# Slot attention: scaling, exponential and sum of the second half on ScalarE in steps that bring in new contexts

**Profiler page.** The page is one execution under the profiler, slowest core; times in us unless marked ns, Lnnn a source line. Parts: engine busy times, 40 slices in busy tenths (PEclk is TensorE's granted clock), DMA queues, the critical chain, the costliest instruction groups (busy, mean ns, idle before and its releaser), DMA issues. The chain is left out here.

```text
span 2345.2 us, 52600 instructions
## 1 busy us (share of the span) xinstructions
PE 1991.8 (85%) x21576; PEld 1527.4 (65%) x21576; DVE 1434.0 (61%) x4023; ACT 1005.6 (43%) x1914; POOL 921.9 (39%) x668
## 2 busy tenths in 40 slices
PE   3998999999952333899999999999999998676998
PEld 2998998989942222466666666666666665474665
DVE  4778778787744223566666666666666665444444
ACT  1334344343310111366666666666666665211221
POOL 2768677677601226233443333443333440030000
PEclk7898998999965565799999999999999999767999
DMA  6215061060002114555545555545455540002000
GB/s 175 79 56 170 2 194 33 30 197 2 1 1 91 41 32 115 131 138 142 138 120 122 122 137 142 140 117 123 122 138 142 139 102 2 18 2 61 1 1 19
DMA packets 118800, 207.32 MB, mean 88 GB/s; under 512 B 12672, under 2 KB 77216, under 8 KB 118560
## 3 DMA queue, kind: packets, MB, share of 16 engines
q1 hardware_dynamic: 117536, 201.86, 33.5%
q0 software_dynamic: 1024, 2.10, 0.4%
HBM read 117.82 MB, written 4.26 MB: 52 GB/s over the span
## 5 line engine op out<-in xcount | busy, mean ns | idle before, releaser
L1166 DVE CUSTOM_DVE_ANT_0 ma_masked_scores<-ma_scores,ma_mask_bias 128x512 bf16<-128x512 f32 (+1 forms) x1024 | 558.6, 573 | 345.3 <-PE ma_scores L1087 342.2
L1234 ACT ACTIVATE ma_eT<-ma_scoresT 128x512 f32<-128x512 f32 (+1 forms) x832 | 480.9, 596 | 169.5 <-PE ma_scoresT L1106 147.3
L1106 PEld LDWEIGHTS ma_scoresT<-ma_q_blocks,ma_k_stack 99*128 99x128 bf16 (+1 forms) x3328 | 259.3, 99 | 177.6 <-issue 21.4
L1087 PE MATMUL ma_scores<-ma_k_stack,ma_q_blocks 96*128 96x512 bf16 (+1 forms) x1024 | 338.9, 342 | 11.2 <-DMA ma_k_stack<-ma_k_parts 3.7
L1106 PE MATMUL ma_scoresT<-ma_q_blocks,ma_k_stack 99*128 99x128 bf16 (+1 forms) x3328 | 322.7, 219 | 0.0
L1104 PE MATMUL ma_scoresT<-ma_eyes,ma_mask_bias 128*128 128x512 bf16 (+1 forms) x832 | 316.5, 380 | 0.0
L513 PE MATMUL sa_scores<-sa_qT,sa_ctxT 128*128 128x64 f32 x2496 | 294.9, 280 | 10.2 <-DMA sa_ctxT<-in_ctxT 9.5
L513 PEld LDWEIGHTS sa_scores<-sa_qT,sa_ctxT 128*128 128x128 f32 x2496 | 293.1, 198 | 11.0 <-issue 9.8
L1033 POOL CAST ma_k_parts<-ma_k_rest 128x1601 bf16<-128x1601 f32 x32 | 48.6, 1517 | 554.6 <-DVE ma_k_rest L1156 554.6
L1117 PE MATMUL ma_sums<-ma_eT,ma_v 128*17 128x128 f32 x6656 | 219.4, 274 | 0.0
L1042 POOL TENSOR_SCALAR ma_mask_bias<-ma_mask_raw 128x1601 bf16<-128x1601 int32 x32 | 180.3, 5634 | 65.3 <-PE ma_scoresT L1106 63.1
(11 more groups left out here) (284 smaller groups left out, 3043.7 us busy)
## 6 DMA issues: line engine op xcount, KB each, us to landing
ma_k_stack<-ma_k_parts SPq DMA_DIRECT2D x384, 200.1 KB
sa_ctxT<-in_ctxT SPq DMA_DIRECT2D x32, 800.5 KB, 7.0
ma_ctxT<-in_ctxT SPq DMA_DIRECT2D x32, 800.5 KB
ma_mask_raw<-in_mask SPq DMA_DIRECT2D x64, 400.2 KB, 6.6
sa_pn<-in_ctx SPq DMA_DIRECT2D x32, 768.0 KB
ma_q_stack<-ma_k_stack SPq DMA_DIRECT2D x12, 256.0 KB, 6.0
tm_w<-in_ew SPq DMA_DIRECT2D x24, 128.0 KB, 2.5
cm_wi<-in_wi SPq DMA_DIRECT2D x1, 2048.0 KB, 8.7
```

The source lines that it names most:

```text
L1087: nc.tensor.matmul(S1[r % 2][:, 0:w], Q[k][0:ROWS, 4 * a + j, :], KS[k][0:ROWS, 4 * a + j, o:o + w], start=True, stop=True).then_inc(score ...
L1106: last = nc.tensor.matmul(out[0:h, 128 * j:128 * j + 128], KS[kb][0:ROWS + 3, 4 * av + j, 128 * ch:128 * ch + h], Q[kb][0:ROWS + 3, 4 * av ...
L1166: nc.vector.tensor_tensor_reduce(out=masked[r % 2][:, 0:w], in0=S1[r % 2][:, 0:w], in1=mb[k][:, o:o + w], scale=1.0, scalar=-3e38, op0=ALU ...
L1234: nc.scalar.activation(ET[g % NE][0:h, :], S2[g % 3][0:h, :], ACT.Exp).then_inc(exped, 1)
```

**Timings so far.**

| what | us |
|---|---|
| time, median of 3 runs (lowest to highest) | 2350.3 (2349.22 to 2352.44) |
| the profiled execution: its own time | 2347.0 |
| the profiled execution: its span | 2345.2 |
| window of 46 to 655 us (slot attention): TensorE busy | 572.62 |
| the same: VectorE busy | 471.76 |
| the same: ScalarE busy | 242.51 |
| the same: GpSimd busy | 427.51 |
| granted TensorE clock in that window, as a share of full speed | 0.93 |

**Computes.**

```python
Pn = rmsnorm(P, input_norm_w)
k_proj = Pn @ Wk.T
v_proj = Pn @ Wv.T
for _ in range(3):
    sn = rmsnorm(slots, slot_norm_w)
    q_proj = sn @ Wq.T
    scores = jnp.einsum('bkd,bmd->bkm', q_proj, k_proj) * SCALE
    attn = jax.nn.softmax(scores, axis=-2)
    attn = attn / (jnp.sum(attn, axis=-1, keepdims=True) + EPS)
    updates = jnp.einsum('bkm,bmd->bkd', attn, v_proj)
    slots = gru_cell(updates, slots, gru_wih, gru_whh, gru_bih, gru_bhh)
```

**Modification.** In steps with a `prepare`, the second half (`b` = 1) is scaled, exponentiated and summed over the slots by ScalarE, with one activation for each of its 13 chunks (the row's inverse norm as the activation's scale, the sum by its accumulator output). GpSimd's multiply and VectorE's sum of this half are left out there. The other steps, and the first half of all steps, are as before.

```diff
+        scaled_at, n = {}, 0
+        for s in range(STEPS):
+            for b in range(NB):
+                if b == 0 or not list(prepared_at(s)):
+                    n += 1
+                    scaled_at[s, b] = n
+
...
-                    scale(s, 1)
+                    if (s, 1) in scaled_at:
+                        scale(s, 1)
...
-                    act.wait_ge(scaled, NB * s + b + 1)
+                    act.wait_ge(scaled, scaled_at[s, b])
                     nc.scalar.activation(e[l][b][:, :, :], e[l][b][:, :, :], ACT.Exp).then_inc(exped, 1)
+
+                def scaled_exp(s, b):
+                    l = s % L
+                    act.wait_ge(rstd, turn_of[pair_of(s), b])
+                    act.wait_ge(centred, NB * s + b + 1)
+                    for ch in range(NC_):
+                        last = nc.scalar.activation(e[l][b][:, ch, :], e[l][b][:, ch, :], ACT.Exp, scale=ms[l][b][:, 2, ch:ch + 1],
+                                                    accum_out=col[l][b][:, 0, ch:ch + 1])
+                    last.then_inc(exped, 1)
...
-                        exp(s, 1)
+                        (exp if (s, 1) in scaled_at else scaled_exp)(s, 1)
...
-                    link(nc.vector.tensor_reduce(out=col[l][b][:, 0, :], in_=e[l][b][:, :, :], op=ALU.add, axis=AX.X))
+                    if (s, b) in scaled_at:
+                        link(nc.vector.tensor_reduce(out=col[l][b][:, 0, :], in_=e[l][b][:, :, :], op=ALU.add, axis=AX.X))
```

**Outcome.** Run time went up by 2.6%.

The changed kernel takes 2411.7 us (median of 4 runs, 2405.3 to 2413.1), the kernel before in the same comparison 2349.9 us (median of 4): a ratio of 1.0261, 95% interval 1.0247 to 1.0275, so slower by some 62 us.

The account below looks back on a forecast made before the run. TensorE bounds most steps, but a circle through VectorE bounds the changed ones. 13 x 0.34 us replacing 0.90, less 0.2, ends the exp about 3.3 us later; 16.5 effective steps x 3.2 us is 53 us, giving 2403 us, range 2380 to 2440.

Parts of the forecast that it names:

- GpSimd's multiply: Removed in 18 of 48 steps, 1.58 us: buys about 0.2 us where the exp waited for it, otherwise nothing.
- a circle through ScalarE and VectorE: In changed steps: second half's exp, two Squares, their two 1.89 us reductions, slot update, then next query and scores.
- VectorE's sum of 1.02 us: Removed in 18 steps; buys nothing, since the reduction behind it waits for the Square to 212.14 anyway.
- Each piece: One of 13 added 64-column activations with its sum read out: estimated 0.28 us, allowed 0.34; together 4.4 us replacing 0.90.
- the allowance: Each activation with its read raised from 0.28 to 0.34 us, as a read may wait for its activation to drain.
- effective steps: Of the 18 changed steps, 16.5 counted at 3.2 us each, 53 us in all.
- the contexts' loads: In the first steps these loads were said to absorb some of the exp's delay.
- upper bound: Slow end: 0.50 us for each activation with more TensorE idling, +5.4 us per step, +90 us, trimmed to 2440 us.

Follow-up runs that it names:

- the half-size filling: The changed kernel with 10 unread TensorE matmuls of 128x64 after a step with one prepare, 20 after one with two, half the first form's: 2418.9 us.

**Why the prediction was right.**

The prediction was 2403 us, 2380 to 2440, slower with 95 in 100; the kernel takes 2411.7 us. The main cause of the measured 62 us: in 18 of 48 steps ScalarE finishes the second half's exp late. The 13 short activations with 13 reads of the accumulator take 4.30 us where one long one took 0.79 before the next could start. In steps where that exp had waited for GpSimd's multiply 0.3 us come back, which leaves 3.2 us. Behind the exp stand the Squares of the next contexts, their reductions on VectorE and the next query. The number that shows it: the kernel before, with nothing changed but 3.4 us of useless ScalarE work ahead of that exp in the same 18 steps, took 2410.9 us in place of 2347.9.

- Where the change acts, the pace was said to be set by a circle through ScalarE and VectorE, and not by TensorE's work: right in the main. TensorE's idle time ahead of the next query is 5.1 us after the change, against 1.6 us before. With the delay put behind the exp instead, so that only the Squares came late, the kernel took 2413.7 us: the path is by the Squares. But the circle as predicted left out one piece of TensorE's. Between the next query and the exp behind it stands the sum over the contexts, 3.1 us at full clock.
- VectorE's sum of 1.02 us was said to buy nothing, as it ended before the Square did: right. With that sum made again beside ScalarE's, the kernel took 2413.1 us.
- GpSimd's multiply was said to buy 0.2 us in some steps and nothing in others. It bought 0.3 us where the exp had waited for it: there the exp started 0.50 us behind the activation ahead of it, and the first of the 13 pieces starts 0.17 to 0.18 us behind it.
- Each piece was priced at 0.34 us with its read, and 0.33 was measured, which is partly luck. The price was made of 0.20 for the activation, 0.08 for the read and 0.06 allowed in case the read has to wait. With the accumulator output left out and VectorE's sum put back, the pieces took 0.24 us and the kernel 2391.4 us; the read adds 0.09. So both parts were too low, and the allowance, for which no row stood, made up for it.
- The Trainium skill ("ScalarE: Activation LUTs", section "What ACT_TABLE_LOAD costs") puts an activation with immediate scale and bias at 186 ns plus 0.833 ns for a column, 93 ns more for each pointer operand, and an overlap of 93 ns between neighbours. For 64 columns with one pointer that works out at an estimate of 332 ns long and 239 ns apart; measured were 335 ns, and 0.24 us apart when the accumulator output was left out.
- The term that fell short is the number of effective steps times the size of one: 16.5 steps of 3.2 us, 53 us, against 61.9 measured in this stage. Two parts make up the missing 9.
- In the first steps the contexts' loads were said to absorb some: 1.5 of the 18 delays, which leaves 4.8 us for the first three steps. They gave 7.4 us, and the reason was wrong: none of their instructions waited for a load. What hid the delay of step 0 was TensorE, whose scores took 11.35 us there at a granted clock of 0.50. The query behind them comes 18.19 us after the step's start in both kernels.
- The other 15 gave with what follows them 54.5 us and not 48. The longer gaps leave TensorE at a lower granted clock (0.54 after one of 3.1 us), its sum over the contexts then takes 5.5 us in place of 3.1, and the next query and exp wait for that. With the gaps filled by matmuls whose results nothing reads, the same stretch of steps 3 to 46 shrank by 9.7 us. That is more than the missing 6.5, since the kernel before had a few such steps itself (16.05 for 14.98 us). The prediction's sum has no term for this. Its upper bound speaks of more idling of TensorE, but not of a lower clock.

**What to carry to other kernels.**

Work moved to an engine that is less busy is still charged to the chain. ScalarE was 43% busy, and yet a microsecond put ahead of its next job lengthened the step in all but the first of these 18 steps. Before moving work, look at what stands behind the move on the same engine, and whether the work taken away ends before something else that the next instruction waits for anyway. Cutting one long activation into 13, for a per-row scale and a sum, multiplies the fixed part of the instruction by 13 and adds a read to each: 0.79 us became 3.10 without the reads and 4.30 with them.

**What the runs showed of the hardware.**

- An activation of 128x64 in fp32 from SBUF to SBUF with a scale per partition takes 337 ns and starts 0.24 us after the one before, in the kernel without the sums. With the accumulator output it is two instructions, of 335 and 188 ns, and the pair starts every 0.33 us.
- An idle stretch of 3.1 us was followed by 7.1 us at a granted clock of 0.54, and one of 1.91 us in the kernel before by 6.8 us at 0.52. With extra matmuls that cut the gap to 0.88 us the sum over the contexts stayed at 3.10 us in steps 23 and 35, but not in step 11 of the same execution (5.60 us), with the same 0.88 us ahead of it. Why stays open.
- In the first steps the granted clock of the changed kernel was 0.50 from 60 to 72 us of the span, although TensorE was busy throughout. With the extra matmuls of the half-size filling it was still 0.50 up to 87 us, and 40 of them in the trace took 8.74 us there, against 4.63 us later. Why stays open.
